# One tile of 128 pixels a frame for a pair's x and result, with the stores in GpSimd's queue

## The chip, the cores and the metric

The kernel runs on one core of a Trainium2 chip. Its time is the device time of one execution in microseconds (us), and lower is better. All work is fp32: every matrix product is made from three TensorE matmuls on operands that are split into a high part (rounded to the matmul's fp32r format) and a low part (what is left).

## The reference

`x` has 128 frames (16 clips of T = 8), 1024 channels and 14 x 14 = 196 pixels. Two 1x1 convolutions enclose a depthwise convolution over the frames of a clip:

```python
y = einsum('nchw,oc->nohw', x, w1) + b1            # 1024 -> 512 channels
z = y.reshape(B, T, IC, H, W)...                   # per clip and pixel: the 8 frames
out = dwconv_t(z, wb1, bb1) + dwconv_t(z, wb2, bb2) + dwconv_t(z, wb3, bb3) + dwconv_t(z, wb4, bb4)   # 1, 3, 5, 7 taps
out = einsum('nihw,oi->nohw', out, w2) + b2        # 512 -> 1024 channels
return x + out
```

## The kernel before

**Tiling.** The 16 x 196 pixels of all clips, laid end to end, are cut into 49 units of SPAN = 64 pixels; a unit with its 8 frames is 512 columns. Channels lie on partitions as `(p k)`: partition p holds channels 8p to 8p+7, its blocks k = 0 to 7. Unit 0 is computed by itself; units a(p) = 2p+1 and b(p) = 2p+2 form pair p, 24 pairs in all. The first convolution of a pair is done with seven half-size products (a Strassen-Winograd scheme, `product`, L330) in place of eight; then come the taps on VectorE (`side`, L820) and ScalarE (`center`), and the second convolution per unit (`conv2`, L349). Into each PSUM bank of `conv2` ScalarE first writes x + b2 (`seed`, L556), so the bank ends with the result; `take_out` (L564) copies the bank back over the same block of x, and this block is stored. So a tile holds first x, then the result.

**Order.** Every engine runs an order that is written out by hand. TensorE takes for pair p: the products A11_B11 and A12_B21 (they read x of unit a(p)), `conv2` of a(p-1) and of b(p-1), then S3, S2, A22, S1 and S4_B22. ScalarE splits an operand into `q_hi` (`split_x` L472, `split_b` L468) and VectorE into `q_lo` (L771) shortly before the product that reads it.

**x and its queue.** `xs` is a ring of 4 units, [128, RING, 8 blocks, 8 frames, 64 pixels] (L96). All loads and stores but two small ones are issued by SyncE's queue in one order (L289 to L295): the 8 blocks of unit u are stored, each as soon as `o_read` says that it is taken out, then unit u+4 is loaded into the same place, two blocks at a time, each pair of blocks after its stores have landed (`out_stored`). A DMA moves one block: 128 partitions x 8 frames x 64 pixels, so 1024 pieces of 256 bytes. A frame of a channel has 196 pixels in a row in memory. Where a unit crosses from one clip to the next, `pieces` (L41) gives two DMAs a block, each again of 1024 pieces, shorter ones.

**Start.** The raw first weights lie in slot 3 of the ring (L125), so unit 3 is loaded once they are split and summed (L282 to L287).

Of the kernel before, what the change touches and what calls it, by code (L numbers as in the profile page):

```python
# [5 lines left out]
P = 128  # L6


def bottleneck_kernel(nc, x, w1, w2, small, small_sizes, out):
# [3 lines left out]
    T = 8  # L13
# [10 lines left out]
    RING = 4  # L24
# [16 lines left out]
    def pieces(u):  # L41

        found, at, end = [], u * SPAN, (u + 1) * SPAN
        while at < end:
            n = min(end - at, HW - at % HW)
            found.append((at // HW, at % HW, n, at - u * SPAN))
            at += n
        return found

    def moved(u):  # L50

        return sum(2 * len(pieces(v)) for v in range(u % RING, u + 1, RING))

    def loaded(u):

        return sum(2 * len(pieces(v)) for v in range(u % RING, u + 1, RING) if v > 0)

# [31 lines left out]
    with ctx:  # L89
# [6 lines left out]
        xs = sb("xs", [P, RING, KB, T, SPAN])  # L96
# [28 lines left out]
        raw = xs[:, 3, :, :, :].rearrange("p k t s -> p (k t s)").rearrange("p (k m o) -> p k m o", k=KB, m=MB)  # L125
# [19 lines left out]
        x_loaded = [[sem(f"x_loaded{r}_{j}") for j in range(KB // 2)] for r in range(RING)]  # L145
        out_stored = [[sem(f"out_stored{r}_{j}") for j in range(KB // 2)] for r in range(RING)]
# [54 lines left out]
        def x_of(u, k0, k1):  # L201
            return xs[:, u % RING, k0:k1, :, :].rearrange("p k t s -> p k (t s)")

# [36 lines left out]
        @block.sync  # L240
        def _(sp):
            def load(u, j):
                for k in (2 * j, 2 * j + 1):
                    for clip, s, n, to in pieces(u):
                        sp.dma_start(xs[:, u % RING, k, :, to:to + n],
                                     x_v[clip, :, :, k, s:s + n]).then_inc(x_loaded[u % RING][j], 16)

            def store_block(u, k):
                sp.wait_ge(o_read, KB * u + k + 1)
                for clip, s, n, of in pieces(u):  # L250
                    sp.dma_start(out_v[clip, :, :, k, s:s + n],
                                 xs[:, u % RING, k, :, of:of + n]).then_inc(out_stored[u % RING][k // 2], 16)

            def store(u, j):
                for k in (2 * j, 2 * j + 1):
                    store_block(u, k)
# [9 lines left out]
            (clip, s, n, to), = pieces(0)  # L266
            for k in range(KB):
                if k > 0:
                    load_w1(k)
                sp.dma_start(xs[:, 0, k, :, to:to + n], x_v[clip, :, :, k, s:s + n]).then_inc(x0_loaded[k], 16)  # L270
            for n in range(KB, len(PARTS)):
                load_w1(n)
            for j in range(KB // 2):
                load(1, j)
            load_w2(0)
            load_w2(1)
            for j in (0, 2, 1, 3):
                load(2, j)
# [17 lines left out]
            u = UNITS - 1  # L296
            for k in range(KB - 1):
                store_block(u, k)
            (clip, s, n, of), = pieces(u)
            for h in range(2):  # L300
                sp.wait_ge(last_read, h + 1)
                t = slice(LAST_PARTS[h], LAST_PARTS[h + 1])
                sp.dma_start(out_v[clip, :, t, KB - 1, s:s + n],
                             xs[:, u % RING, KB - 1, t, of:of + n]).then_inc(last_stored, 16)
            for u in range(UNITS - RING, UNITS):
                for j in range(KB // 2):
                    short = u == UNITS - 1 and j == KB // 2 - 1
                    sp.wait_ge(out_stored[u % RING][j], 16 * (moved(u) - (1 if short else 0)))
            sp.wait_ge(last_stored, 32)

        @block.gpsimd
        def _(pool):
            nc.gpsimd.memset(zeros[:, :], 0.0).then_inc(zeros_ready, 1)
            pool.wait_ge(params_loaded, 16)
            n = 0
            for t in (kernels[2], kernels[1], kernels[0]):
                reach = t.shape[2] // 2
                mid = taps[:, :, MID - reach:MID + reach + 1]
                nc.gpsimd.tensor_tensor(mid, mid, t, ALU.add).then_inc(pool_step, 1)
                n += 1  # L320
# [5 lines left out]
            nc.gpsimd.tensor_tensor(bias[:, :], bias[:, :], at['bb4'], ALU.add).then_inc(params_ready, 1)  # L326

# [117 lines left out]
        def _(act):  # L445
# [7 lines left out]
            def split_x0(k):  # L453
                act.wait_ge(x0_loaded[k], 16)
                nc.scalar.activation(q_hi[:, k // KH, k % KH, :], x_of(0, k, k + 1)[:, 0, :],
                                     ACT.Copy).then_inc(x0_hi_ready, 1)
# [11 lines left out]
            def split_b(n, h, raw):  # L468
                act.wait_ge(*used[n - 2])
                nc.scalar.activation(q_hi[:, n % 2, half(h), :], raw, ACT.Copy).then_inc(b_hi_ready, 1)  # L470

            def split_x(n, u, kh, h):  # L472
                act.wait_ge(x_loaded[u % RING][(KB // 4) * kh + h], 16 * loaded(u))
                split_b(n, h, x_half(u, kh, h))

            def split_t(p, i, h):
                act.wait_ge(t_ready, 8 * p + 2 * (i - S3_T3) + h + 1)
                split_b(operand_of(p, i), h, yd[:, T_AT[h], :, :])
# [77 lines left out]
            def seed(u, k):  # L556

                if u == 0 and k < OB:

                    act.wait_ge(first_y, k + 1)  # L560
                nc.scalar.activation(o_ps[k % OB][:, 0:COLS], x_of(u, k, k + 1)[:, 0, :], ACT.Identity,  # L561
                                     bias=b2_t[:, k:k + 1]).then_inc(o_seeded, 1)

            def take_out(u, k):  # L564
                act.wait_ge(o_done, KB * u + k + 1)
                nc.scalar.activation(x_of(u, k, k + 1)[:, 0, :], o_ps[k % OB][:, 0:COLS], ACT.Copy).then_inc(o_read, 1)  # L566
# [4 lines left out]
                if v < UNITS:  # L571
                    act.wait_ge(x_loaded[v % RING][n // 2], 16 * loaded(v))
# [172 lines left out]
            x_last = x_of(UNITS - 1, KB - 1, KB)[:, 0, :]  # L745
            for k in range(KB - 1):
                take_out(b(PAIRS - 1), k)
                if k == OB:
                    act.wait_ge(o_read, KB * (UNITS - 1) + k + 1)
                    cols = slice(LAST_PARTS[1] * SPAN, COLS)  # L750
                    nc.scalar.activation(last_ps[1][:, cols], x_last[:, cols], ACT.Identity,
                                         bias=b2_t[:, KB - 1:KB]).then_inc(last_seeded, 1)
            for h in range(2):
                act.wait_ge(last_done, h + 1)
                cols = slice(LAST_PARTS[h] * SPAN, LAST_PARTS[h + 1] * SPAN)
                nc.scalar.activation(x_last[:, cols], last_ps[h][:, cols], ACT.Copy).then_inc(last_read, 1)

        @block.vector
        def _(dve):
# [5 lines left out]
            def split_x0(k):  # L765
                dve.wait_ge(x0_hi_ready, k + 1)
                nc.vector.tensor_tensor(q_lo[:, k // KH, k % KH, :], x_of(0, k, k + 1)[:, 0, :],
                                        q_hi[:, k // KH, k % KH, :].bitcast(f32),
                                        ALU.subtract).then_inc(x0_lo_ready, 1)

            def split_b(n, g, h, raw):  # L771
                dve.wait_ge(b_hi_ready, 2 * g + h + 1)
                nc.vector.tensor_tensor(q_lo[:, n % 2, half(h), :], raw, q_hi[:, n % 2, half(h), :].bitcast(f32),  # L773
                                        ALU.subtract).then_inc(b_lo_ready, 1)
# [5 lines left out]
            def split_t(p, i, h):  # L780
                split_b(operand_of(p, i), b_of(p, i), h, yd[:, T_AT[h], :, :])

            def sum_t(p, i, h):
# [3 lines left out]
                t = yd[:, T_AT[h], :, :]  # L787
                if i == S3_T3:
                    dve.wait_ge(x_loaded[b(p) % RING][h], 16 * loaded(b(p)))
                    dve.wait_ge(x_loaded[b(p) % RING][KB // 4 + h], 16 * loaded(b(p)))  # L790
# [300 lines left out]
```

## Time and profile before

| | |
|---|---|
| median of 3 runs | 2015.78 us (2015.52 to 2015.97) |
| the profiled execution | 2015.47 us, its span 2013.7 us |
| TensorE busy | 2008.6 us, 8854 matmuls |
| VectorE, ScalarE, GpSimd busy | 1507.5, 1225.3, 2.4 us |
| SyncE's DMA queue | 209.65 MB, 93.4% of the 16 DMA engines' span |

The span runs from the first to the last instruction of the profiled execution; 1.8 us of its time lie outside. A matmul's row shows 389 ns since matmuls overlap in the array: the distance between two starts is what one costs. A row of SyncE's queue (SPq) gives the time in which it issued a group of DMAs, waits between them included; a DMA lands some us after its issue.

### The profile page before, as it was taken

The numbers are of one execution on the slowest core, as the hardware profiler recorded it, in microseconds if no ns is written. First come the engines' busy times: TensorE is split into PE (matmuls) and PEld (weight loads), VectorE is DVE, ScalarE is ACT, GpSimd is POOL, SyncE is SP. The second block draws the span as 40 slices with busy tenths as digits, with TensorE's granted clock in tenths as the row PEclk, the third lists the DMA queues.
The fourth block names the chain that finished last, engine by engine and source line by source line (L and its number), as shares of the span: only waits on it lengthen the run. The fifth ranks groups of instructions, "written<-read, shape, count | busy, mean of one in ns | idle before, by whom it ended". The sixth has DMA issues, their size and how long they took to land.

```text
span 2013.7 us, 24293 instructions
## 1 busy us (share of the span) xinstructions
PE 2008.6 (100%) x8854; PEld 1659.6 (82%) x8854; DVE 1507.5 (75%) x2124; ACT 1225.3 (61%) x1739; POOL 2.4 (0%) x11
## 2 busy tenths in 40 slices
PE   9999999999999999999999999999999999999999
PEld 7888888888888888888888888888888888888887
DVE  7978777686686866867868668687686786866874
ACT  6665665665556656665566565665666556655555
POOL 0000000000000000000000000000000000000000
PEclk9999999999999999999999999999999999999999
DMA  9998949989699899999897997968969779598796
GB/s 210 109 135 75 142 82 95 127 67 133 93 96 135 55 125 101 103 131 65 114 101 104 121 91 103 97 123 90 111 93 104 129 81 110 102 110 119 71 62 84
DMA packets 1069592, 211.39 MB, mean 105 GB/s; under 512 B 1065376, under 2 KB 1069472, under 8 KB 1069472
## 3 DMA queue, kind: packets, MB, share of 16 engines
q1 hardware_dynamic: 1069184, 209.65, 93.4%
q8 instruction: 70, 1.15, 0.3%
q14 instruction: 50, 0.41, 0.1%
q10 hardware_dynamic: 288, 0.18, 0.0%
HBM read 107.00 MB, written 102.76 MB: 104 GB/s over the span
## 4 chain that ended last, share of the span: by engine, by line
PE 99%; DMA 0%; SPq 0%; ACT 0%; issue 0%
PE o_ps L361 18%; PE o_ps L363 18%; PE o_ps L362 18%; PE w_ps L344 9%; PE w_ps L345 9%; PE w_ps L346 9%; PE z_ps L344 6%; PE z_ps L345 6%; PE z_ps L346 6%; PE o_ps L400 0%; PE o_ps L403 0%; PE o_ps L406 0%; DMA xs<-x_dram 0%; PE o_ps L387 0%; PE o_ps L386 0%; PE o_ps L385 0%
## 5 line engine op out<-in xcount | busy, mean ns | idle before, releaser
L833 DVE SCALAR_TENSOR_TENSOR yd<-yd,params 128x448 f32<-128x448 f32 (+2 forms) x1176 | 638.9, 610 | 0.0
L361 PE MATMUL o_ps<-q_hi,w_hi 128*128 128x512 f32 x1564 | 608.5, 389 | 0.1
L362 PE MATMUL o_ps<-q_lo,w_hi 128*128 128x512 f32 x1564 | 608.4, 389 | 0.0
L363 PE MATMUL o_ps<-q_hi,w_lo 128*128 128x512 f32 x1564 | 608.4, 389 | 0.0
L566 ACT ACTIVATE xs<-o_ps 128x512 f32<-128x512 f32 x391 | 232.7, 595 | 377.3 <-PE o_ps L363 374.1
L773 DVE TENSOR_TENSOR q_lo<-yd,q_hi 128x1024 fp32r<-128x1024 f32 x192 | 234.5, 1223 | 282.3 <-ACT q_hi L470 282.3
L361 PEld LDWEIGHTS o_ps<-q_hi,w_hi 128*128 128x128 f32 x1564 | 293.5, 188 | 61.4 <-issue 0.5
L362 PEld LDWEIGHTS o_ps<-q_lo,w_hi 128*128 128x128 f32 x1564 | 293.5, 188 | 61.0
L363 PEld LDWEIGHTS o_ps<-q_hi,w_lo 128*128 128x128 f32 x1564 | 293.5, 188 | 60.9
L344 PE MATMUL w_ps<-q_hi,wc_hi 128*128 128x512 f32 x768 | 298.8, 389 | 0.0
L345 PE MATMUL w_ps<-q_lo,wc_hi 128*128 128x512 f32 x768 | 298.8, 389 | 0.0
L346 PE MATMUL w_ps<-q_hi,wc_lo 128*128 128x512 f32 x768 | 298.8, 389 | 0.0
L561 ACT ACTIVATE o_ps<-xs,params 128x512 f32<-128x512 f32 x392 | 271.4, 693 | 36.8 <-ACT xs L566 1.1
L470 ACT ACTIVATE q_hi<-yd 128x1024 fp32r<-128x1024 f32 x192 | 202.1, 1053 | 139.7 <-PE z_ps L346 65.0
L773 DVE TENSOR_TENSOR q_lo<-xs,q_hi 128x1024 fp32r<-128x1024 f32 x144 | 175.6, 1220 | 78.6 <-ACT q_hi L470 78.5
L344 PE MATMUL z_ps<-q_hi,wc_hi 128*128 128x512 f32 x576 | 224.1, 389 | 0.0
L345 PE MATMUL z_ps<-q_lo,wc_hi 128*128 128x512 f32 x576 | 224.1, 389 | 0.0
L346 PE MATMUL z_ps<-q_hi,wc_lo 128*128 128x512 f32 x576 | 224.1, 389 | 0.0
L470 ACT ACTIVATE q_hi<-xs 128x1024 fp32r<-128x1024 f32 x144 | 144.7, 1052 | 102.9 <-PE w_ps L346 63.3
L839 DVE TENSOR_TENSOR q_lo<-yd,q_hi 128x512 fp32r<-128x512 f32 x196 | 126.3, 686 | 107.0 <-ACT q_hi L554 107.0
L346 PEld LDWEIGHTS w_ps<-q_hi,wc_lo 128*128 128x128 f32 x768 | 144.1, 188 | 29.9
L344 PEld LDWEIGHTS w_ps<-q_hi,wc_hi 128*128 128x128 f32 x768 | 144.1, 188 | 29.9
(54 smaller groups left out, 1335.2 us busy)
## 6 DMA issues: line engine op xcount, KB each, us to landing
xs<-x_dram SPq DMA_DIRECT2D x272, 256.0 KB, 5.2
out_dram<-xs SPq DMA_DIRECT2D x271, 256.0 KB, 6.4
xs<-x_dram SPq DMA_DIRECT2D x16, 240.0 KB, 4.0
out_dram<-xs SPq DMA_DIRECT2D x16, 240.0 KB, 7.9
xs<-x_dram SPq DMA_DIRECT2D x16, 224.0 KB, 4.1
out_dram<-xs SPq DMA_DIRECT2D x16, 224.0 KB, 8.0
xs<-x_dram SPq DMA_DIRECT2D x16, 208.0 KB, 4.1
out_dram<-xs SPq DMA_DIRECT2D x16, 208.0 KB, 8.3
```

The lines of the kernel that those rows point to most:

```text
L344: nc.tensor.matmul(o, hi, qh, start=(k == 0 and starts), stop=False, skip_group_check=adds)
L345: nc.tensor.matmul(o, hi, ql, start=False, stop=False, skip_group_check=adds)
L346: last = nc.tensor.matmul(o, lo, qh, start=False, stop=(k == KH - 1), skip_group_check=adds)
L361: nc.tensor.matmul(o, hi, q_hi[:, n % 2, j, :], start=False, stop=False, skip_group_check=True)
L362: nc.tensor.matmul(o, hi, q_lo[:, n % 2, j, :], start=False, stop=False, skip_group_check=True)
L363: last = nc.tensor.matmul(o, lo, q_hi[:, n % 2, j, :], start=False, stop=(j == MB - 1), skip_group_check=True)
L470: nc.scalar.activation(q_hi[:, n % 2, half(h), :], raw, ACT.Copy).then_inc(b_hi_ready, 1)
L561: nc.scalar.activation(o_ps[k % OB][:, 0:COLS], x_of(u, k, k + 1)[:, 0, :], ACT.Identity, bias=b2_t[:, k:k + 1]).then_inc(o_seeded, 1)
L566: nc.scalar.activation(x_of(u, k, k + 1)[:, 0, :], o_ps[k % OB][:, 0:COLS], ACT.Copy).then_inc(o_read, 1)
L773: nc.vector.tensor_tensor(q_lo[:, n % 2, half(h), :], raw, q_hi[:, n % 2, half(h), :].bitcast(f32), ALU.subtract).then_inc(b_lo_ready, 1)
L833: nc.vector.scalar_tensor_tensor(d, yd[:, y_of(p, q), c, of], taps[:, m, tap:tap + 1], d, ALU.mult, ALU.add).then_inc(sides_done[q], 1)
L839: nc.vector.tensor_tensor(q_lo[:, n % 2, m, :], yd[:, place_of(u, m), m % MH, :], q_hi[:, n % 2, m, :].bitcast(f32), ALU.subtract).then_in ...
```

## The change

Unit 0 has a tile of its own, `x0`. The x of pair p, both units side by side, lies in `xs[p % 2]`, [128, 8 blocks, 8 frames, 128 pixels]; there are two such tiles in the room of the four slots. A block of a pair is loaded and stored at once for both units: pieces of 128 pixels, 512 bytes, or two DMAs a block where the pair crosses a clip's end. A pair's block is stored when unit b(p)'s block is taken out; the loads of pair p+2 wait for the stores of pair p. All stores are in GpSimd's queue, and SyncE's queue has loads alone. `x0` and the raw weights lie in the room of `xs[1]`, so its first load comes in two halves: blocks 4 to 7 when the weights are done with, blocks 0 to 3 when unit 0 is stored. The first pair is loaded and the last one stored by units, as before. The reads and writes of x by ScalarE and VectorE now step over the other unit's 64 pixels in each frame; their number and sizes are the same.

```diff
-        xs = sb("xs", [P, RING, KB, T, SPAN])
+        xs = [None, None]
+        xs[0] = sb("xs0", [P, KB, T, 2 * SPAN])
+        x1_at = nc.sbuf_base
+        xs[1] = sb("xs1", [P, KB, T, 2 * SPAN])
+        x0 = nc.alloc_sbuf_tensor_at("x0", [P, KB, T, SPAN], f32, offset=x1_at)
+        raw = nc.alloc_sbuf_tensor_at("raw", [P, KB, MB, P], f32, offset=x1_at + 4 * KB * COLS)
...
+    def pieces_of_pair(p):
+        return pieces((2 * p + 1) * SPAN, 2 * SPAN)
...
         @block.sync
-            for j in range(KB // 2):
-                load(3, j)
-
-            for u in range(UNITS - 1):
+            for j in range(KB // 4, KB // 2):
+                load(1, j)
+
+            for j in range(KB // 4):
+                for k in range(4 * j, 4 * j + 4):
+                    sp.wait_ge(out0_stored[k], 16)
+                load(1, j)
+            for p in range(2, PAIRS):
                 for j in range(KB // 2):
-                    store(u, j)
-                if u + RING < UNITS:
-                    for j in range(KB // 2):
-                        sp.wait_ge(out_stored[u % RING][j], 16 * moved(u))
-                        load(u + RING, j)
+                    sp.wait_ge(out_stored[p % 2][j], 16 * stored(p - 2))
+                    load(p, j)
...
         @block.gpsimd
+            for k in range(KB):
+                store_block(0, k, out0_stored[k])
+
+            for p in range(PAIRS - 1):
+                for k in range(KB):
+                    pool.wait_ge(o_read, KB * b(p) + k + 1)
+                    for clip, s, n, of in pieces_of_pair(p):
+                        pool.dma_start(out_v[clip, :, :, k, s:s + n],
+                                       xs[p % 2][:, k, :, of:of + n]).then_inc(out_stored[p % 2][k // 2], 16)
+            for k in range(KB):
+                store_block(UNITS - 2, k, last_pair_stored)
+            u = UNITS - 1
+            for k in range(KB - 1):
+                store_block(u, k, last_pair_stored)
...
+            for h in range(2):
+                pool.wait_ge(last_read, h + 1)
...
```

SyncE's queue in the middle of the program, before the change: the end of a unit's load, 8 stores of a whole unit (`out_dram<-xs`), the load of a unit that crosses a clip's end in two DMAs a block, and the first stores of the next unit, which crosses one too.

```order
L245 DMA xs<-x_dram 128x8x64 [waits out_stored2_3]
L245 DMA xs<-x_dram 128x8x64
L251 DMA out_dram<-xs 128x8x64 [waits o_read] x8
L245 DMA xs<-x_dram 128x8x36 [waits out_stored3_0]
L245 DMA xs<-x_dram 128x8x28
L245 DMA xs<-x_dram 128x8x36
L245 DMA xs<-x_dram 128x8x28
```

The same queue now: loads alone, of a pair that crosses a clip's end and of the next pair, which doesn't.

```order
L277 DMA xs<-x_dram 128x8x96 [waits out_stored1_3]
L277 DMA xs<-x_dram 128x8x32
L277 DMA xs<-x_dram 128x8x96
L277 DMA xs<-x_dram 128x8x32
L277 DMA xs<-x_dram 128x8x128 [waits out_stored0_0]
L277 DMA xs<-x_dram 128x8x128
L277 DMA xs<-x_dram 128x8x128 [waits out_stored0_1]
```

The stores have left this queue. They stand in GpSimd's, which had no DMA before; here the end of a pair with two DMAs a block, a pair with one, and the start of the next.

```order
L362 DMA out_dram<-xs 128x8x96 [waits o_read]
L362 DMA out_dram<-xs 128x8x32
L362 DMA out_dram<-xs 128x8x128 [waits o_read] x8
L362 DMA out_dram<-xs 128x8x36 [waits o_read]
L362 DMA out_dram<-xs 128x8x92
```

Each store waits for one block only, and nothing but a store stands behind a store. The tile of a whole pair is busy until the last of its 8 or 16 stores has landed.

## Rows read from the trace of the kernel before

**Rows 1.** The page: span, busy time of the engines, granted clock by fortieths

```profile
span 2013.7 us, 24293 instructions
PE 2008.6 (100%) x8854; PEld 1659.6 (82%) x8854; DVE 1507.5 (75%) x2124; ACT 1225.3 (61%) x1739; POOL 2.4 (0%) x11
...
PEclk9999999999999999999999999999999999999999
```

**Rows 2.** Stretches: us, PE, PEld, DVE, ACT, POOL busy (count), clock, DMA share, GB/s

```profile
260.00:340.00 80.00, 80.00 (x354) 66.24 (x354) 59.57 (x84) 49.25 (x70) 0.00 (x0) 1.00 0.96 103
1000.00:1100.00 100.00, 100.00 (x443) 82.81 (x442) 74.90 (x112) 62.57 (x91) 0.00 (x0) 1.00 0.92 101
```

**Rows 3.** The page: SyncE's DMA queue, and the chain that ended last

```profile
q1 hardware_dynamic: 1069184, 209.65, 93.4%
...
PE 99%; DMA 0%; SPq 0%; ACT 0%; issue 0%
```

**Rows 4.** Timeline of SyncE's queue at four places: start us, us, line, count

```profile
14.49 10.06 SPq L245 DMA_DIRECT2D xs<-x_dram  x8
...
60.56 14.62 SPq L245 DMA_DIRECT2D xs<-x_dram  x16
75.23 13.13 SPq L251 DMA_DIRECT2D out_dram<-xs  x8
...
1020.18 15.03 SPq L245 DMA_DIRECT2D xs<-x_dram  x16
1035.25 29.39 SPq L251 DMA_DIRECT2D out_dram<-xs  x16
...
1615.68 21.48 SPq L245 DMA_DIRECT2D xs<-x_dram  x16
...
1770.88 23.58 SPq L251 DMA_DIRECT2D out_dram<-xs  x16
```

**Rows 5.** Stores (L251), loads (L245), last two stores (L303): issue ns, landing us

```profile
L251 SPq DMA_DIRECT2D out_dram<-xs x511: 372/924/5322, 75.2 to 2007.5; - x171
...
DMA to landing us min/median/max: 2.6/7.7/13.4
...
L245 SPq DMA_DIRECT2D xs<-x_dram x504: 373/1066/4251, 14.5 to 1873.5; - x168
...
DMA to landing us min/median/max: 2.2/4.7/10.1
```

**Rows 6.** ScalarE's timeline, one pair: first and last block of b taken out, splits of x

```profile
1021.86 0.60 ACT L566 ACTIVATE xs<-o_ps 128x512 f32<-128x512 f32 x1 [0.35 <-PE o_ps L363]
...
1041.92 0.58 ACT L566 ACTIVATE xs<-o_ps 128x512 f32<-128x512 f32 x1
...
1062.72 2.01 ACT L470 ACTIVATE q_hi<-xs 128x1024 fp32r<-128x1024 f32 x2 [1.67 <-PE z_ps L346]
...
1068.16 2.01 ACT L470 ACTIVATE q_hi<-xs 128x1024 fp32r<-128x1024 f32 x2 [0.39 <-PE w_ps L346]
```

**Rows 7.** VectorE's and TensorE's timeline where product A12_B21 of the next pair begins

```profile
1071.00 1.22 DVE L773 TENSOR_TENSOR q_lo<-xs,q_hi 128x1024 fp32r<-128x1024 f32 x1
...
1073.34 0.39 PE L344 MATMUL w_ps<-q_hi,wc_hi 128*128 128x512 f32 x1
```

**Rows 8.** ScalarE's timeline near the start: unit 0's first and last block out, pair 1's x

```profile
48.33 0.59 ACT L566 ACTIVATE xs<-o_ps 128x512 f32<-128x512 f32 x1
...
66.17 0.58 ACT L566 ACTIVATE xs<-o_ps 128x512 f32<-128x512 f32 x1
...
83.52 2.01 ACT L470 ACTIVATE q_hi<-xs 128x1024 fp32r<-128x1024 f32 x2 [1.14 <-PE z_ps L346]
```

**Rows 9.** The end: ScalarE's last copies, the last two stores of SyncE's queue

```profile
2006.88 0.60 ACT L566 ACTIVATE xs<-o_ps 128x512 f32<-128x512 f32 x1 [2.12 <-PE o_ps L363]
2008.99 0.49 ACT L756 ACTIVATE xs<-o_ps 128x384 f32<-128x384 f32 x1 [1.51 <-PE o_ps L387]
2010.28 0.28 ACT L756 ACTIVATE xs<-o_ps 128x128 f32<-128x128 f32 x1 [0.80 <-PE o_ps L387]
...
2009.51 1.45 SPq L303 DMA_DIRECT2D out_dram<-xs x2
```

More of the change, by code:

```diff
@@ L39, in bottleneck_kernel, with pieces, pieces_of, loaded @@
     out_v = out.rearrange("(b t) (p k) h w -> b p t k (h w)", t=T, k=KB)
-    def pieces(u):
-        found, at, end = [], u * SPAN, (u + 1) * SPAN
+    def pieces(at, n=SPAN):
+        found, to, end = [], 0, at + n
         while at < end:
-            n = min(end - at, HW - at % HW)
-            found.append((at // HW, at % HW, n, at - u * SPAN))
-            at += n
-        return found
[L50 to L56, printed above, removed]
+            m = min(end - at, HW - at % HW)
+            found.append((at // HW, at % HW, m, to))
+            at, to = at + m, to + m
+        return found
+    def pieces_of(u):
+        return pieces(u * SPAN)
+    def pieces_of_pair(p):
+        return pieces((2 * p + 1) * SPAN, 2 * SPAN)
+    def loaded(p):
+        return sum(2 * len(pieces_of_pair(v) if v > 0 else pieces_of(1)) for v in range(p % 2, p + 1, 2))
+    def stored(p):
+        return sum(2 * len(pieces_of_pair(v)) for v in range(p % 2, p + 1, 2))
     def first_of(p):
@@ L144, in bottleneck_kernel @@
         params_loaded = sem("params_loaded")
-        x_loaded = [[sem(f"x_loaded{r}_{j}") for j in range(KB // 2)] for r in range(RING)]
-        out_stored = [[sem(f"out_stored{r}_{j}") for j in range(KB // 2)] for r in range(RING)]
+        x_loaded = [[sem(f"x_loaded{r}_{j}") for j in range(KB // 2)] for r in range(2)]
+        x2_loaded = [sem(f"x2_loaded{j}") for j in range(KB // 2)]
+        out0_stored = [sem(f"out0_stored{k}") for k in range(KB)]
+        out_stored = [[sem(f"out_stored{r}_{j}") for j in range(KB // 2)] for r in range(2)]
+        last_pair_stored = sem("last_pair_stored")
         pool_step = sem("pool_step")
@@ L201, in x_of, with x_block, by_frames, x_ready @@
         def x_of(u, k0, k1):
-            return xs[:, u % RING, k0:k1, :, :].rearrange("p k t s -> p k (t s)")
+            if u == 0:
+                return x0[:, k0:k1, :, :]
+            side_of = SPAN * ((u - 1) % 2)
+            return xs[(u - 1) // 2 % 2][:, k0:k1, :, side_of:side_of + SPAN]
+        def x_block(u, k):
+            return x_of(u, k, k + 1)[:, 0, :, :]
+        def by_frames(v):
+            if len(v.shape) == 2:
+                return v.rearrange("p (t s) -> p t s", s=SPAN)
+            return v.rearrange("p k (t s) -> p k t s", s=SPAN)
+        def x_ready(u, j):
+            p = (u - 1) // 2
+            if u == 2:
+                return x2_loaded[j], 32 * len(pieces_of(u))
+            return x_loaded[p % 2][j], 16 * loaded(p)
         def x_half(u, kh, h):
@@ L241, in _, with load, load_alone @@
         def _(sp):
-            def load(u, j):
+            def load(p, j):
                 for k in (2 * j, 2 * j + 1):
[L244 to L254, printed above, removed]
+                    for clip, s, n, to in pieces_of_pair(p):
+                        sp.dma_start(xs[p % 2][:, k, :, to:to + n],
+                                     x_v[clip, :, :, k, s:s + n]).then_inc(x_loaded[p % 2][j], 16)
+            def load_alone(u, j):
                 for k in (2 * j, 2 * j + 1):
-                    store_block(u, k)
+                    for clip, s, n, to in pieces_of(u):
+                        sp.dma_start(x_block(u, k)[:, :, to:to + n],
+                                     x_v[clip, :, :, k, s:s + n]).then_inc(x_ready(u, j)[0], 16)
             def load_w1(n):
@@ L264, in load_w2 @@
                              w2[:, :, 2 * j:2 * j + 2, :]).then_inc(w2_loaded[j], 16)
-            (clip, s, n, to), = pieces(0)
+            (clip, s, n, to), = pieces_of(0)
             for k in range(KB):
@@ L269, in _ @@
                     load_w1(k)
-                sp.dma_start(xs[:, 0, k, :, to:to + n], x_v[clip, :, :, k, s:s + n]).then_inc(x0_loaded[k], 16)
+                sp.dma_start(x0[:, k, :, to:to + n], x_v[clip, :, :, k, s:s + n]).then_inc(x0_loaded[k], 16)
             for n in range(KB, len(PARTS)):
@@ L273, in _ @@
             for j in range(KB // 2):
-                load(1, j)
+                load_alone(1, j)
             load_w2(0)
@@ L277, in _ @@
             for j in (0, 2, 1, 3):
-                load(2, j)
+                load_alone(2, j)
             load_w2(2)
@@ L285, in _ @@
             sp.wait_ge(s_lo_ready[S3_T3], 1)
-            for j in range(KB // 2):
-                load(3, j)
-            for u in range(UNITS - 1):
-                for j in range(KB // 2):
-                    store(u, j)
-                if u + RING < UNITS:
-                    for j in range(KB // 2):
-                        sp.wait_ge(out_stored[u % RING][j], 16 * moved(u))
-                        load(u + RING, j)
[L296 to L305, printed above, removed]
+            for j in range(KB // 4, KB // 2):
[5 more added lines that the diff above has]
+            for p in range(2, PAIRS):
+                for j in range(KB // 2):
+                    sp.wait_ge(out_stored[p % 2][j], 16 * stored(p - 2))
+                    load(p, j)
+            for p in (PAIRS - 3, PAIRS - 2):
                 for j in range(KB // 2):
-                    short = u == UNITS - 1 and j == KB // 2 - 1
-                    sp.wait_ge(out_stored[u % RING][j], 16 * (moved(u) - (1 if short else 0)))
+                    sp.wait_ge(out_stored[p % 2][j], 16 * stored(p))
+            sp.wait_ge(last_pair_stored, 16 * (KB * len(pieces_of(UNITS - 2)) + KB - 1))
             sp.wait_ge(last_stored, 32)
@@ L326, in _, with store_block @@
             nc.gpsimd.tensor_tensor(bias[:, :], bias[:, :], at['bb4'], ALU.add).then_inc(params_ready, 1)
+            def store_block(u, k, stored_one):
+                pool.wait_ge(o_read, KB * u + k + 1)
+                for clip, s, n, of in pieces_of(u):
+                    pool.dma_start(out_v[clip, :, :, k, s:s + n],
+                                   x_block(u, k)[:, :, of:of + n]).then_inc(stored_one, 16)
+            for k in range(KB):
[4 more added lines that the diff above has]
+                    for clip, s, n, of in pieces_of_pair(p):
+                        pool.dma_start(out_v[clip, :, :, k, s:s + n],
+                                       xs[p % 2][:, k, :, of:of + n]).then_inc(out_stored[p % 2][k // 2], 16)
[4 more added lines that the diff above has]
+                store_block(u, k, last_pair_stored)
+            (clip, s, n, of), = pieces_of(u)
+            for h in range(2):
+                pool.wait_ge(last_read, h + 1)
+                t = slice(LAST_PARTS[h], LAST_PARTS[h + 1])
+                pool.dma_start(out_v[clip, :, t, KB - 1, s:s + n],
+                               x_block(u, KB - 1)[:, t, of:of + n]).then_inc(last_stored, 16)
         @block.tensor
@@ L469, in split_b @@
                 act.wait_ge(*used[n - 2])
-                nc.scalar.activation(q_hi[:, n % 2, half(h), :], raw, ACT.Copy).then_inc(b_hi_ready, 1)
+                nc.scalar.activation(by_frames(q_hi[:, n % 2, half(h), :]), raw, ACT.Copy).then_inc(b_hi_ready, 1)
             def split_x(n, u, kh, h):
-                act.wait_ge(x_loaded[u % RING][(KB // 4) * kh + h], 16 * loaded(u))
+                act.wait_ge(*x_ready(u, (KB // 4) * kh + h))
                 split_b(n, h, x_half(u, kh, h))
@@ L571, in take_out @@
                 if v < UNITS:
-                    act.wait_ge(x_loaded[v % RING][n // 2], 16 * loaded(v))
+                    act.wait_ge(*x_ready(v, n // 2))
                     act.wait_ge(o_read, KB * u + k + 1)
@@ L766, in split_x0 @@
                 dve.wait_ge(x0_hi_ready, k + 1)
[L767 to L768 removed]
+                nc.vector.tensor_tensor(by_frames(q_lo[:, k // KH, k % KH, :]), x_block(0, k),
+                                        by_frames(q_hi[:, k // KH, k % KH, :]).bitcast(f32),
                                         ALU.subtract).then_inc(x0_lo_ready, 1)
@@ L772, in split_b @@
                 dve.wait_ge(b_hi_ready, 2 * g + h + 1)
-                nc.vector.tensor_tensor(q_lo[:, n % 2, half(h), :], raw, q_hi[:, n % 2, half(h), :].bitcast(f32),
-                                        ALU.subtract).then_inc(b_lo_ready, 1)
+                nc.vector.tensor_tensor(by_frames(q_lo[:, n % 2, half(h), :]), raw,
+                                        by_frames(q_hi[:, n % 2, half(h), :]).bitcast(f32), ALU.subtract).then_inc(b_lo_ready, 1)
             def split_x(p, i, h):
@@ L786, in sum_t @@
                 b12, b22 = x_half(b(p), 0, h), x_half(b(p), 1, h)
-                t = yd[:, T_AT[h], :, :]
+                t = by_frames(yd[:, T_AT[h], :, :])
                 if i == S3_T3:
-                    dve.wait_ge(x_loaded[b(p) % RING][h], 16 * loaded(b(p)))
-                    dve.wait_ge(x_loaded[b(p) % RING][KB // 4 + h], 16 * loaded(b(p)))
+                    dve.wait_ge(*x_ready(b(p), h))
+                    dve.wait_ge(*x_ready(b(p), KB // 4 + h))
                     if h == 0:
```

19 lines of the change are left out of this document (9 added, 10 removed).

## The prediction, made before the changed kernel ran

> **What bounds the kernel now.** I read the page's first part, then stretches, the chain, SyncE's queue, and last the timelines of one pair. The first part has TensorE busy for 2008.6 of 2013.7 us at the full clock [rows 1]; the reader is to see that nothing else comes near. In a stretch of 80 us from the middle there are 354 matmuls, so one starts every 0.226 us, and in another 443 in 100 us, the same [rows 2]. 8854 matmuls x 0.2265 us = 2005 us; what is left, 8 us, is the wait for the first x, a thinner start and the last store. The chain says it again: 99% TensorE [rows 3]. The change takes no matmul away and shortens none. So it can gain at most those 8 us at both ends, and it doesn't shorten the work there. What it can do is make TensorE wait for x.
>
> The second resource is the DMA engines: SyncE's queue takes 93.4% of their time [rows 3], 0.92 to 0.96 in the middle [rows 2]. This costs nothing as long as the loads come in time. The change halves the number of pieces but packs them into a shorter part of each pair's 81.6 us, so that is where I look.
>
> **The change part by part.**
>
> *Number of DMAs.* Stores go from 513 to 329 (8 + 8 pairs x 8 + 15 pairs x 16 + 17), x loads from 512 to 328; two DMAs a block remain for the 15 of the 23 whole pairs that cross a clip's end. Each still has 1024 pieces. The work on the DMA engines falls by about a third, all beside TensorE: gain 0.
>
> *Loads later.* Before, x of unit a(p+1) was asked for a whole unit earlier. Now it is loaded after both units of pair p-1 are stored, and a pair's store starts only when block 0 of b(p-1) is taken out, at 1021.86 + 0.60 = 1022.46 in the pair shown; the last block is out at 1041.92 + 0.58 = 1042.50 [rows 6]. ScalarE reads the new x at 1062.72 (blocks 0 to 3) and 1068.16 (4 to 7) [rows 6]. The second is the tight one: the second split of it begins near 1069.2, VectorE's half is done at 1071.00 + 1.22 = 1072.22, and TensorE, which starts this product at 1073.34 [rows 7], needs it 6 matmuls later, at 1074.70. That is 2.5 us of slack, so the last load may land at 1071.7. The window for 8 stores of blocks and 8 loads is 1071.7 - 1022.5 = 49.2 us.
>
> What must fit for a pair that crosses a clip's end and is followed in its tile by another such: 16 stores and 16 loads. SyncE's rows give the price of one DMA with the engines full, since issue then waits for them. Stores: 23.58/16 = 1.47 and 29.39/16 = 1.84 us, whole units 13.13/8 = 1.64. Loads: 15.03/16 = 0.94 to 21.48/16 = 1.34, whole units 10.06/8 = 1.26 [rows 4]. The pieces now are twice as long on average, so I take 1.6 and 1.2, near the rows of 256-byte pieces. Sum 16 x (1.6 + 1.2) = 44.8 us, plus 2.2 us until the last has landed [rows 5]: 1022.5 + 47.0 = 1069.5, 2.2 us before the deadline. The ends: 16 x (1.47 + 0.94) = 38.6, 8.3 us early, and 16 x (1.84 + 1.34) = 50.9, 3.9 us late. I cost it at 0, since this sum lets nothing overlap, while two queues now feed the same engines; the cover is those 2.2 us, no more. If it is gone, TensorE waits for x in these pairs and everything behind shifts, for the next pair's stores start from TensorE's own work. Pairs with one DMA a block on either side have half the DMAs on that side, with pieces of 512 bytes; at worst double the price of 256-byte ones, they are no worse than the case above.
>
> *GpSimd issues the stores.* No row shows what it takes GpSimd to issue a DMA of 1024 pieces. From below: 0.37 us, the least that SyncE took; from above: 5.3 us, its longest, with the engines full; its median is 0.92 [rows 5]. I take 1.5 us, above that median since GpSimd has nothing but stores to issue and no row speaks for it being quicker. It is hidden as long as 16 issues, 1022.5 + 16 X, leave room for the last store's landing (2.6 us), four loads (4.8) and their landing (2.2): 16 X <= 39.6, so X <= 2.5 us. At 1.5 us the stores are all issued at 1046.5. Cost 0. Behind a waiting store stand only later stores; who waits for them is SyncE's load, nobody else.
>
> The Trainium skill ("DMA: Bandwidth & Descriptors", Specifications) puts the first byte of a DMA from GpSimd at about 1 us, of one from SyncE at 0.6 us. By that the last store would come 0.4 us later; no row here has one from GpSimd.
>
> *Start.* Unit 0's blocks are out from 48.9 to 66.75 [rows 8]. The last store is issued at 68.3 and lands 2.6 to 7.7 us later [rows 5], at 71 to 76; then come 4 loads (4 to 5.4 us) and 2.2 to 4.7 us to landing, so 77 to 86. Blocks 2 and 3 of pair 1's x are split near 84.5 [rows 8] with the same 2.5 us behind it, 87. Cost 0, with up to 1 us for the worst end. The loads of blocks 4 to 7, issued from 60.56 as before, took 14.62 us for 16 [rows 4], now 8 of them.
>
> *End.* The last two stores begin behind ScalarE's copies at 2009.48 and 2010.56, and the span ends 3.1 us after [rows 9]. In GpSimd's queue the store of block 6 (out at 2007.48) is issued at 2008.98, the next, three quarters as large, 1.1 us later at 2010.6, the last in 0.4 us at 2011.0 instead of 2010.96 [rows 9]. At 0.37 us nothing changes; at 5.3 the backlog of 15 stores against a block each 2.72 us would be 39 us. I take +1 us for the new path.
>
> *Engines' reads of x.* ScalarE and VectorE step over 64 pixels a frame; same counts and elements. VectorE has 25% of its time free and ScalarE 37% or more in both stretches [rows 2], and TensorE never reads x itself. Cost 0 at both ends: even a tenth on each of these rows, 0.1 us, stays within the 2.5 us of slack.
>
> **Sum.** 2015.47 (profiled execution) + 0 + 0 + 0.5 (start) + 1 (end) = 2017.0 us. The median of the runs shown, 2015.78, is 0.3 above that execution; so against it I say +1.2 us. About 4 us (0.2%) is what a measurement of this kernel can tell from no change, so this is "same".
>
> **The rivals.**
>
> *A, slower: the DMA engines do not finish in the window.* Place: the second half of x, ScalarE's L470 ahead of product A12_B21. It decides from a sum of 47.0 us for 16 stores and 16 loads. For it: the rows at the upper end, 1.84 and 1.34, occur in this kernel, and the share of 0.92 to 0.96 tells of no reserve. Against: two queues, and a third fewer DMAs in total. Price: up to 3.9 us in 7 pairs of two and two DMAs, and up to 3 in 7 more with two-DMA stores; 7 x 3.9 + 7 x 3 = 48, so 2020 to 2065 us, the middle 2040. Chance 0.22.
>
> *B, slower: GpSimd issues more slowly than 2.5 us a DMA.* Place: the same wait. In 14 pairs with 16 stores ahead of a load it costs 16 x (X - 2.5): at 3 us 8 x 14 = 112, so 2130; at 4 us 336, so 2350; at 5.3 us about 630, so 2650, and the end adds tens. For it: GpSimd did nothing of the kind before, and 1024 pieces are many. Against: SyncE's median of 0.92. Chance 0.18.
>
> *C, slower: VectorE holds up GpSimd's issue.* VectorE is busy 75% [rows 1], in instructions of up to 1.22 us [rows 7]. If each store waits for one of them, X = 1.5 + 1.2 = 2.7 us and the price is 14 x 16 x 0.2 = 45 us: 2062. Chance 0.05. The Trainium skill ("SBUF — State Buffer", Who interferes with whom) says that GpSimd is locked out while VectorE runs in a two-port mode, and that a tensor_tensor of two operands, as on VectorE's row here, has none.
>
> *D, faster:* fewer pieces let the first loads or the end be quicker. But the first loads are the same DMAs as before, and the 8 us above are all there is. 2011, chance 0.02.
>
> *E: the change doesn't do what it says.* The listed queues show the 512-byte DMAs and the stores at their place, so no chance.
>
> **How the numbers follow.** The forecast has 0.53. Its own range is 2014.5 to 2019.5. Same (2011.8 to 2019.8): 0.53 of it and nothing of the others, 0.53. Slower: 0.22 + 0.18 + 0.05 = 0.45. Faster 0.02. The predicted time is the likeliest case's, 2017.0. For 8 in 10 the range must reach beyond rival A and C and into B: A and C end at 2065, together 0.80 with the forecast; from B I take in the part up to X = 3 us, 2130, which leaves about 0.13 above. The low end 2014.0 leaves out D.
>
> **What would show each step.** Right: TensorE's idle time stays under 1 us after the start, 354 matmuls in 80 us; ScalarE's L470-like splits of x wait for TensorE as before and never for a DMA; GpSimd's stores of a two-DMA pair take about 24 us from first to last; the DMA share falls to about two thirds. A: splits of x wait for DMA xs<-x_dram by 1 to 4 us in two-DMA pairs, with GpSimd's stores issued at 1.5 to 1.9 us each and landings long. B: the same wait, tens of us, with GpSimd's rows at over 2.5 us a store even where the engines are idle. C: issue times that follow VectorE's instructions. I am wrong if TensorE's matmuls come at another pace than 0.226 us, or if the time falls by more than 4 us.

## The result, and the profile after

The change makes the kernel slower: 2081.77 us (median of 4, 2079.55 to 2087.63) against 2015.73 us beside it, a ratio of 1.0332 with a 95% interval of 1.0310 to 1.0354. That is 66 us. The changed kernel was measured twice more beside experiments, at 2051.68 and 2076.00 us, while the kernel before stayed between 2014.7 and 2016.0 in all of its runs. So the loss has a size that depends on where it ran, 37 to 66 us, and always the same sign. A "place" below is a chip: the first four experiments ran on one, the next four on a second and the last four on a third. The changed kernel lost 37 us on the second and 60 on the third; on the first its nearest relative, the control of the first experiment, lost 34.

The page after; its parts answer to [rows 1] and [rows 3].

```profile
span 2081.0 us, 23926 instructions
PE 2031.2 (98%) x8854; PEld 1668.0 (80%) x8854; DVE 1509.7 (73%) x2124; ACT 1223.4 (59%) x1739; POOL 293.3 (14%) x340
...
q1 hardware_dynamic: 345328, 106.85, 29.7%
q0 software_dynamic: 31504, 102.78, 29.1%
```

Read it together with the page before. The DMA engines' share falls from 93.4% to 29.7 + 29.1 = 59%, so a reader of the averages would say that the change did its work. But the span grew by 67.3 us, and TensorE accounts for it in two parts: its idle time went from 5.1 to 49.8 us, and its *busy* time from 2008.6 to 2031.2 us with the same 8854 matmuls. 22.6 us of the loss lie in TensorE's busy time, most of them in matmuls that start further apart (below).

Who waited for whom, after (us in total, times, longest):

```profile
POOL out_dram L362 <- issue: 251.4, 45, 9.5
ACT q_hi L518 <- DMA xs<-x_dram: 108.5, 39, 7.1
...
PE z_ps L392 <- ACT yd L537: 29.7, 8, 6.6
```

Before, no split of x waited for a DMA after the start. Now ScalarE's splits (L518) do, 39 times. The first row is GpSimd standing still although it waits for no semaphore that the profile shows.

GpSimd's timeline for one pair that crosses a clip's end (16 stores) and whose tile then takes another such pair:

```profile
548.27 1.76 POOL L362 DMA_DIRECT2D out_dram<-xs  x2 [49.38 <-ACT xs L614]
550.97 1.76 POOL L362 DMA_DIRECT2D out_dram<-xs  x2 [0.94 <-ACT xs L614]
553.71 1.76 POOL L362 DMA_DIRECT2D out_dram<-xs  x2 [0.97 <-ACT xs L614]
556.41 0.89 POOL L362 DMA_DIRECT2D out_dram<-xs  x1 [0.94 <-ACT xs L614]
560.89 3.51 POOL L362 DMA_DIRECT2D out_dram<-xs  x4 [3.58 <-issue]
571.96 3.52 POOL L362 DMA_DIRECT2D out_dram<-xs  x4 [7.56 <-issue]
583.24 0.89 POOL L362 DMA_DIRECT2D out_dram<-xs  x1 [7.76 <-issue]
```

Issuing costs 0.89 us a store. After seven it pauses, then goes on by fours. The chain of work that ended last, over the same pair, in order of time (an excerpt):

```profile
577.08 8.42 SPq L277
...
600.39 5.36 DMA xs<-x_dram
605.78 1.07 ACT q_hi L518
606.87 1.24 DVE q_lo L822
...
610.35 0.43 PE w_ps L392
610.78 0.43 PE w_ps L393
...
614.61 0.23 PE o_ps L411
```

A single load was held up at issue for 8.4 us; the last one was issued at 600.39 and landed at 605.75, 57.5 us after the first store. Then come ScalarE, VectorE, and matmuls that start 0.43 us apart, nearly twice the 0.23 of a few us later. The stretches around it say why (us, busy times, granted clock, DMA share, GB/s):

```profile
548.00:606.00 58.00, 53.93 (x232) 44.10 (x230) 32.93 (x39) 28.44 (x38) 14.10 (x16) 0.97 1.02 146
...
606.00:613.00 7.00, 5.22 (x16) 3.86 (x15) 6.13 (x11) 4.06 (x7) 0.00 (x0) 0.76 0.00 0
613.00:640.00 27.00, 27.00 (x120) 22.32 (x120) 22.98 (x39) 17.60 (x28) 0.41 (x1) 1.00 0.00 1
```

In the window the DMA engines are full (1.02), and right after it they have nothing to do. TensorE idled some 4 us before 598 and some 2 after 606, and its granted clock is at 0.76 in the second stretch, a mix of the 2.4 and 1.2 GHz levels, and back at 1.00 in the third.

**Where the 67.3 us lie.** Call a pair that crosses a clip's end, with two DMAs a block, a crossing pair. The first stores of successive pairs are 81.6 us apart where nothing waits. They are later by 8.0, 9.7, 10.3, 8.9, 7.9, 6.3 and 4.6 us behind the seven places where a tile goes from a crossing pair to a crossing pair, and by 1.6 in all behind four others: 57.3 us, called the windows' loss below. The start has 7.1: unit 2's last block is out at 151.3 before, and its store begins at 158.4 now. Behind the last copy of ScalarE come 6.1 us instead of 3.1. 57.3 + 7.1 + 3.0 = 67.4.

### The profile page after: what moved, and what is told of

Its sections match the earlier page's. It is cut to its first block, busy times and chain, and to the rows that moved or that the text cites. A ratio compares the mean times of both kernels' runs of the same rounds, so it can differ in the third digit from the quotient of the medians.

```text
span 2081.0 us, 23926 instructions
## 1 busy us (share of the span) xinstructions
PE 2031.2 (98%) x8854; PEld 1668.0 (80%) x8854; DVE 1509.7 (73%) x2124; ACT 1223.4 (59%) x1739; POOL 293.3 (14%) x340
## 3 DMA queue, kind: packets, MB, share of 16 engines
q1 hardware_dynamic: 345328, 106.85, 29.7%
q0 software_dynamic: 31504, 102.78, 29.1%
## 4 chain that ended last, share of the span: by engine, by line
PE 67%; SPq 15%; DMA 7%; DVE 6%; issue 3%; ACT 1%; POOL 1%; POOLq 0%; DVEq 0%; ACTq 0%
SPq L277 14%; PE o_ps L409 14%; PE o_ps L411 14%; PE o_ps L410 14%; PE w_ps L392 5%; PE w_ps L394 5%; PE w_ps L393 5%; DMA out_dram<-xs 4%; PE z_ps L392 3%; PE z_ps L393 3%; PE z_ps L394 3%; DVE yd L882 3%; DMA xs<-x_dram 3%; DVE q_lo L822 1%; POOL out_dram L362 1%
## 5 line engine op out<-in xcount | busy, mean ns | idle before, releaser
L362 POOL DMA_DIRECT2D out_dram<-xs x304 | 268.3, 886 | 1675.8 <-ACT xs L614 1424.2
L614 ACT ACTIVATE xs<-o_ps 128x512 f32<-128x512 f32 x383 | 228.2, 596 | 354.0 <-PE o_ps L411 352.8
L609 ACT ACTIVATE o_ps<-xs,params 128x512 f32<-128x512 f32 x384 | 266.0, 693 | 36.4 <-ACT xs L614 1.1
L518 ACT ACTIVATE q_hi<-yd 128x1024 fp32r<-128x1024 f32 x192 | 202.0, 1053 | 139.7 <-PE z_ps L394 65.0
L518 ACT ACTIVATE q_hi<-xs 128x1024 fp32r<-128x1024 f32 x144 | 147.4, 1055 | 203.7 <-DMA xs<-x_dram 108.5
L392 PE MATMUL z_ps<-q_hi,wc_hi 128*128 128x512 f32 x576 | 230.3, 400 | 29.7 <-ACT yd L537 29.7
L393 PE MATMUL z_ps<-q_lo,wc_hi 128*128 128x512 f32 x576 | 228.4, 397 | 0.0
```

The costliest lines, as they stand in the source:

```text
L362: pool.dma_start(out_v[clip, :, :, k, s:s + n], xs[p % 2][:, k, :, of:of + n]).then_inc(out_stored[p % 2][k // 2], 16)
L392: nc.tensor.matmul(o, hi, qh, start=(k == 0 and starts), stop=False, skip_group_check=adds)
L393: nc.tensor.matmul(o, hi, ql, start=False, stop=False, skip_group_check=adds)
L518: nc.scalar.activation(by_frames(q_hi[:, n % 2, half(h), :]), raw, ACT.Copy).then_inc(b_hi_ready, 1)
L609: nc.scalar.activation(by_frames(o_ps[k % OB][:, 0:COLS]), x_block(u, k), ACT.Identity, bias=b2_t[:, k:k + 1]).then_inc(o_seeded, 1)
```

## The experiments

Theory E: in a crossing pair the 16 DMA engines can't move 16 stores and 16 loads in the window between b's blocks and the next x (rival A). Theory R, formed from GpSimd's pauses: the room for the descriptors of its DMAs is full after seven stores.

**Room for descriptors.** No room for more of it is left in the on-chip memory, so both kernels do without half of w2's low part and copy half of its high part from the other half: as many matmuls, in the same order, on other weights, so that their results are not the reference's.

```diff
-        w2_lo = sb("w2_lo", [P, MB, KB, P], f32r)
+        w2_lo = sb("w2_lo", [P, MB, KB // 2, P], f32r)
...
-    nc = _bacc.Bacc("TRN2", target_bir_lowering=False, num_devices=1, dynamic_dma_scratch_size=8192)
+    nc = _bacc.Bacc("TRN2", target_bir_lowering=False, num_devices=1, dynamic_dma_scratch_size=16384)
```

> Control for the next run: the change, but the low half of w2 is kept for output blocks 0 to 3 alone and used again for 4 to 7 (and the high half of blocks 4 to 7 is copied from blocks 0 to 3), which frees 8 KB a partition and leaves out two weight loads and two VectorE splits at the start; matmul count and order are unchanged. Both theories: 2078 to 2086 us, as the change (2082).

> The same kernel with twice the room for the descriptors of GpSimd's DMAs (16384 for 8192 bytes). Theory R (the room is full after 7 stores, and GpSimd waits until 4 have landed): the waits of up to 9 us between groups of 4 stores vanish, the last store of a 16-store pair is issued about 15 us earlier, and the time falls to 2016 to 2040. Theory E (the 16 DMA engines can't move 16 stores and 16 loads in the window, whoever waits): GpSimd's waits vanish too, but landings get longer by as much and the time stays at 2070 to 2085.

Measured: 2049.10 us (1.0167, 1.0152 to 1.0182) and 2045.08 us (1.0147, 1.0132 to 1.0163), both beside 2015.04. The control was not 2082, and I first took that for a doing of the smaller w2; the base measured later, 2051.68, says that it was the place. In the second, GpSimd's timeline of a crossing pair has no pause:

```profile
540.56 1.76 POOL L360 DMA_DIRECT2D out_dram<-xs  x2 [59.79 <-ACT xs L618]
543.27 1.76 POOL L360 DMA_DIRECT2D out_dram<-xs  x2 [0.94 <-ACT xs L618]
...
554.15 1.76 POOL L360 DMA_DIRECT2D out_dram<-xs  x2 [0.94 <-ACT xs L618]
556.88 1.76 POOL L360 DMA_DIRECT2D out_dram<-xs  x2 [0.97 <-ACT xs L618]
560.60 1.76 POOL L360 DMA_DIRECT2D out_dram<-xs  x2 [1.95 <-ACT xs L618]
```

Each block's two stores leave as soon as the block is out, the last 22 us after the first instead of 36. Yet ScalarE still waits for x:

```profile
ACT q_hi L522 <- DMA xs<-x_dram: 46.2, 21, 3.6
```

The control has 54.6 there. The room is what stops GpSimd (that part of R is shown), but taking the stop away moved the time by 4 us, with intervals that overlap. Measured as above, between the first stores of successive pairs, the windows' loss went from 30.0 to 23.6 us; the start and the end took 2.7 us more. These figures, like those of the windows' loss below, are from one profiled execution each. So R has a part, about a fifth of the windows' loss at this place, and as the main cause it fell. At the slower place the larger room was not tried.

**Stores in SyncE's queue.**

```diff
+            for p in range(PAIRS - 1):
...
+                for k in range(KB):
+                    store_pair_block(p, k)
+                    if k in (3, 5, 7):
+                        reload((k - 3) // 2)
+                reload(3)
```

> The change with all stores back in SyncE's queue, among the loads: blocks 0 to 3 of a pair, reload of blocks 0 and 1, stores 4 and 5, reload 2 and 3, stores 6 and 7, the rest. No descriptor room of GpSimd's is involved. Theory R: 2016 to 2040. Theory E: 2060 to 2100, since the same 32 DMAs lie in the same window.

Measured: 2055.71 us (1.0202, 1.0187 to 1.0217). It lies outside R's range and just under E's, which I had set for the slower place. But the total can't be set beside that of the changed kernel as it stands, since one queue also changes the start. There the loads of pair 1 stand between unit 0's stores, and ScalarE waits far longer:

```profile
89.97 1.06 ACT L525 ACTIVATE q_hi<-xs 128x1024 fp32r<-128x1024 f32 x1 [7.40 <-DMA xs<-x_dram]
100.51 1.06 ACT L525 ACTIVATE q_hi<-xs 128x1024 fp32r<-128x1024 f32 x1 [9.48 <-DMA xs<-x_dram]
```

The start costs 17.0 us here (by so much later than in the kernel before pair 1's first block is ready to be stored), against 1.5 in the control beside it. The windows' loss is 22.8 us, against 30.0 in the control and 23.6 with the larger room. So with no store of GpSimd's at all, three quarters of that loss stay, and both ways to take its stop away give back the same 6 to 7 us.

**Unit a stored early.** In crossing pairs, `store_block` for a's 8 blocks, then for b's.

```diff
+                units = (b(p),) if len(store_pieces(p)) == 1 else (a(p), b(p))
+                for v in units:
+                    for k in range(KB):
+                        if len(units) == 2:
+                            store_block(v, k, out_stored[p % 2][k // 2])
...
```

> The change, but in pairs that cross a clip's end each unit is stored by itself, so a's 8 blocks leave while b is still being computed: 24 stores instead of 16 a pair, but only 8 to 16 of them after b's first block. Theory E: less work lies in the window, 2016 to 2035. Theory R: fewer outstanding stores in the window as well where b is whole, 2016 to 2045. It tells whether the window is the place at all; if the time stays at 2080, the late loads have another cause.

Measured: 2023.46 us (1.0042, 1.0028 to 1.0057). The windows' loss falls to 1.4 us. 24 stores a pair are cheaper than 16, because half of the bytes leave before the window opens. (These four ran without the changed kernel beside them; the before kernel had 2015.04 there and 2015.10 in the next group, whose base was 2051.68.)

**Whole pieces.** The two lists of pieces, each replaced by one DMA a block. A crossing pair then loads, or stores, 128 pixels of one clip instead of its own, so the results are not the reference's. The edit for the loads, of which that for the stores is the like:

```diff
+    def loads_of_pair(p):
+        clip, s, n, to = pieces_of_pair(p)[0]
+        return [(clip, min(s, HW - 2 * SPAN), 2 * SPAN, 0)]
...
-                    for clip, s, n, to in pieces_of_pair(p):
+                    for clip, s, n, to in loads_of_pair(p):
```

> The changed kernel once more, as the base for the three runs beside it. The first four experiments may have had quicker DMA engines than the run of the change: if so 2045 to 2060 us here, if not 2078 to 2086. All theories alike.

> The change with one DMA a block for every load of a pair, also where it crosses a clip's end: it loads 128 pixels from inside one clip instead (other pixels than it should). Loads of a crossing pair become 8 DMAs of 512-byte pieces instead of 16 shorter ones; stores stay. Theory E, if loads weigh as I costed them (1.2 us a DMA of 256-byte pieces, up to double for 512): a third to half of the loss goes. If the loss goes almost wholly, it hangs on the loads' pieces; if under a fifth goes, on the stores.

> The change with one DMA a block for every store of a pair, which puts the results of a crossing pair at 128 pixels inside one clip (partly over others). 8 stores of 512-byte pieces for 16 shorter ones; loads stay. Theory E: if stores are the dearer part, as 1.6 against 1.2 us says, at least half of the loss goes, 2015 to 2035. Theory R expects the same, since 8 stores hardly fill the room.

> Both of these at once: every pair has 8 loads and 8 stores of 512-byte pieces. Theory E: the steady loss is gone, and what is left is the start's and the end's: 2017 to 2024 us. If pairs with whole pieces lose time too, 2030 or more.

Measured, all beside 2015.10: base 2051.68 (1.0183, 1.0162 to 1.0204), loads whole 2023.32 (1.0039, 1.0024 to 1.0054), stores whole 2019.71 (1.0025, 1.0015 to 1.0035), both 2017.19 (1.0010, 1.0001 to 1.0020). The same bytes go through the same queues at the same point of the program; only the number and length of the pieces changed, and which pixels they are. My expectation for the loads (a third to half) was wrong: 28 of 37 us went, and with the stores 32. With the loads whole GpSimd still pauses (202.7 us in all, 193.7 in the base), which says again that its pauses are not the main cause. The parts don't add up, since the loss is what exceeds a window: halving either side brings most pairs under it. With both, the waits for x come down to one:

```profile
q1 hardware_dynamic: 220528, 106.84, 24.8%
q0 software_dynamic: 28432, 102.77, 19.3%
...
ACT q_hi L526 <- DMA xs<-x_dram: 1.9, 1, 1.9
```

The base's own waits, against the first profile's 108.5 and 251.4, show what differs between places:

```profile
POOL out_dram L362 <- issue: 193.7, 43, 8.6
ACT q_hi L518 <- DMA xs<-x_dram: 56.6, 23, 4.9
```

The share of GpSimd's queue is 26.2% there and 29.1 in the first profile for the same 102.78 MB. A store landed after 8.5 us in the median, against 9.5. The pair above had its last load landed 54.3 us after its first store instead of 57.5.

**GpSimd's queue alone**, in the kernel before.

```diff
@@ sync
...
-                for j in range(KB // 2):
-                    store(u, j)
...
@@ gpsimd
...
+            for u in range(UNITS):
+                for k in range(KB - (1 if u == UNITS - 1 else 0)):
+                    store_block(u, k)
```

> The kernel before with its stores moved to GpSimd's queue and nothing else: ring of 4 units, 256-byte pieces, loads of a unit when that unit is stored. If GpSimd's queue itself costs (issue, descriptors, VectorE in the way): over 2020 us. If the loss lies in the window that a pair's tile leaves, as theory E has it: 2014 to 2018.

Measured: 2016.61 us beside 2015.49 (1.0005, 0.9996 to 1.0015): the same. GpSimd pauses here even more:

```profile
POOL out_dram L310 <- issue: 274.4, 59, 8.7
```

but no split of x waits after the start. My reading is that the ring of four units leaves late stores the time they need, since a load here waits for the stores of one unit and not of a whole pair.

**The start turned round, and the best of it.**

```diff
-        x0 = nc.alloc_sbuf_tensor_at("x0", [P, KB, T, SPAN], f32, offset=x1_at)
-        raw = nc.alloc_sbuf_tensor_at("raw", [P, KB, MB, P], f32, offset=x1_at + 4 * KB * COLS)
+        x0 = nc.alloc_sbuf_tensor_at("x0", [P, KB, T, SPAN], f32, offset=x1_at + 4 * KB * COLS)
+        raw = nc.alloc_sbuf_tensor_at("raw", [P, KB, MB, P], f32, offset=x1_at)
...
-            for j in range(KB // 4, KB // 2):
+            for j in range(KB // 4):
...
-                load(1, j)
+                load(1, KB // 4 + j)
```

> The change with the start turned round: the raw weights lie under blocks 0 to 3 of the second tile and unit 0's x under 4 to 7, so pair 1's blocks 0 to 3, which are read first, are loaded as soon as the weights are done with. The first waits of ScalarE for x (8 us in the trace of the change, near 87 and 92) should vanish or halve: 3 to 7 us below the change beside it, the steady waits as they are.

> Crossing pairs stored by units (as in the experiment that gave 2023) and the start turned round. What is left of the loss is mainly the start's: 2016 to 2020 us, no faster than before, since TensorE's own work is the floor.

> The changed kernel a third time, as the base beside these. 2045 to 2085 us, by how quick the DMA engines of this chip are; the kernel before has stayed at 2015 to 2016 wherever it ran.

Measured, beside 2015.49: base 2076.00 (1.0301, 1.0285 to 1.0316), start turned 2070.89 (1.0278, 1.0263 to 1.0293), that and a stored early 2031.76 (1.0082, 1.0065 to 1.0099). The medians differ by 5.1 us, with intervals that overlap; the profiles show it more clearly, with unit 2's last store at 151.88 where the base beside it has 157.71. The last kernel did not reach the 2016 to 2020 I expected, a range that I had set by the quicker place; its profile still holds 32.7 us of waits for x. Relative to its base it gained 44 of 60 us. No version beats the kernel before.

## Why the prediction came out as it did

*What bounds the kernel*: right. TensorE's work is the floor; nothing tried went below the kernel before.

*The window* was the right place and its deadline held: of 49.2 us, windows filled within 49.1 lost at most 0.1 us, those filled in 49.6 and 49.8 us lost 0.6 and 0.8. *Its filling* is the step that failed. I put 16 x (1.6 + 1.2) + 2.2 = 47.0 us, 2.2 us inside the window, with 38.6 + 2.2 to 50.9 + 2.2 as ends; measured are 57.5 us (54.3 at the quicker place), above even the upper end. The term that was too small is the price of a DMA, (1.6 + 1.2)/2 = 1.4 us on average. It was read from the time in which SyncE issued a group, as if issue then went at the pace of the engines. The page has another price [rows 1, 3]: 93.4% of 2013.7 us is 1881 us of the engines' time for 1025 DMAs of x and results, at most 1.83 us each with the weights' loads counted in. The estimate from it is 32 x 1.83 = 58.7 us, which alone exceeds the window; the changed kernel's stretch of 58 us at a share of 1.02 is 59.2 us of the engines' time for the same 32 DMAs, 1.85 each. The prediction's own "falls by about a third" was right (93.4% to 59%) and rests on this price, so its two sums did not agree. "Twice as long on average" was wrong too: in a crossing pair the two pieces of a row are 256 bytes on average, as in a whole unit of before. Two queues did not help either: at the same place the windows lose 22.8 us with one and 23.6 with two and the larger room. What the issue rows leave out is the time in which SyncE waited for a block to be taken out, in the kernel before (us in total, times, longest):

```profile
SPq L251 <- ACT xs L566: 730.3, 243, 32.8
```

The DMA engines' share over the whole of the two stretches in [rows 2] was 0.92 and 0.96 all the same, so they worked on through those waits at what had been issued.

*Rival A*, to which I gave 0.22, is what happened, and at its point of decision. Its price, 48 us at most, is of the size of the steady loss of 57.3 us partly by chance: I spread it over 14 pairs, 3.9 and 3 us each. In truth seven pairs lose 4.6 to 10.3 us each, and those whose tile goes on to a pair of whole loads lose nearly nothing. And I left out the clock: after some us of idleness, matmuls start 0.43 us apart instead of 0.23, which makes up most of the 22.6 us by which TensorE's busy time grew. *The likeliest case*, "same" with 0.53, was wrong; the range up to 2130 holds the result because A and B were in it.

*GpSimd's issue*: 1.5 us was too much, it is 0.89 us, near SyncE's 0.92, so Rival B fell as it was put. What GpSimd does have, a stop after seven stores, I had not thought of. With its stops the 16 stores took 35.9 us from the first to the end of the last (548.27 to 584.13), not the 24 that I expected, and not far from the 39.6 that the working allowed; it cost 6 to 7 us of the windows' loss at the quicker place. *Rival C* fell too: 304 stores took 883 to 897 ns each, beside a VectorE that was busy 73% of the time. *Start*: I allowed 0.5 us and had up to 1 in the worst case; it cost 7.1. ScalarE's timeline has both splits of blocks 0 to 3 late, which it read at 83.5 and 84.5 before [rows 8]:

```profile
86.64 1.06 ACT L518 ACTIVATE q_hi<-xs 128x1024 fp32r<-128x1024 f32 x1 [4.03 <-DMA xs<-x_dram]
91.90 1.06 ACT L518 ACTIVATE q_hi<-xs 128x1024 fp32r<-128x1024 f32 x1 [4.21 <-DMA xs<-x_dram]
```

These are the blocks that wait for unit 0's stores, behind the loads of 4 to 7; with the places turned round unit 2's last store came 5.8 us earlier. *End*: 3.0 us instead of 1. The store of unit 48's block 6 was issued at 2073.80, behind a pause of 3.52 us, just before the two last ones, in GpSimd's timeline:

```profile
2073.80 0.89 POOL L352 DMA_DIRECT2D out_dram<-xs  x1 [3.52 <-issue]
2074.68 1.53 POOL L373 DMA_DIRECT2D out_dram<-xs  x2
```

*Reads of x over a gap*: right at 0, ScalarE 1223.4 and VectorE 1509.7 us busy against 1225.3 and 1507.5.

By the Trainium skill ("DMA: Bandwidth & Descriptors", Specifications), pieces of 512 bytes and more are those that run at line rate. No run here shows that rate, but the shares point the same way: with whole pieces on both sides the two queues take 44% for the bytes that had 93.4% before. That is 889 us for 417 DMAs, 2.13 us each, for pieces of up to twice the length of before, at 1.83 each. In two pairs of three the change doesn't reach that length, since the clip's end cuts the row, and such a pair takes two DMAs a block where a whole one takes one.

## What to carry to other kernels

A mean share of a resource says little once the work is bunched: here the DMA engines went from 93% to 59% busy and became the bound, because coarser tiles freed their room late and left 49 us a pair for all of it. When buffers get coarser, write down the window between the last release and the first use, and fill it with the work of the worst case, not of the mean. Take the price of a DMA from the engines' busy share divided by the number of DMAs, not from the time in which a queue issued them: here these differed by almost a third, and the sum had a cover of 5% of the window. Where pieces are short, count the DMAs and not the bytes. And make the first move of data earlier, even at the price of more and smaller DMAs, as storing unit a early did.

## What the runs showed of the hardware

GpSimd issues a DMA of 1024 pieces in 0.89 us, whatever their length (16 to 512 bytes) and beside a busy VectorE. With 8192 bytes of room for descriptors it issued seven of a crossing pair's stores, then paused and mostly went on by fours; with 16384 there was no pause between the 16 stores of the pair shown. The same program differed by 30 us between places (2051.68 and 2081.77). At the slower one the packets of the stores took 13% more of the engines' time (29.1% of 2081.0 us against 26.2% of 2045.3), those of the loads 1% more (29.7% against 29.9%), and the window shown took 57.5 us against 54.3. The kernel before moved by less than 1 us between the places: a kernel at the edge of a window is also one whose time isn't fixed.
